# Four graph layers: one inverse root for two norms, index tables read in place, and the last layer's mask and residual rows taken elsewhere

**Profile.** The page is one execution under the profiler, slowest core; times in us unless marked ns, Lnnn a source line. Parts: engine busy times, 40 slices in busy tenths (PEclk is TensorE's granted clock), DMA queues, the critical chain, the costliest instruction groups (busy, mean ns, idle before and its releaser), DMA issues. The chain is left out here.

```text
span 3930.8 us, 60955 instructions
## 1 busy us (share of the span) xinstructions
PE 2835.4 (72%) x15479; PEld 1909.1 (49%) x15479; DVE 3107.7 (79%) x7196; ACT 2649.5 (67%) x6247; POOL 2490.2 (63%) x2371
## 2 busy tenths in 40 slices
PE   3777774577888488888888688888838998878200
PEld 2444442355666366555556444444415776766200
DVE  5999996789999699999999589888867886777200
ACT  3989985477888678787787489888855776222000
POOL 4777772577777566666665567666603444777576
PEclk9999997688887799999999799999968999999655
DMA  3777775699887456565565478777746776999311
GB/s 119 258 243 251 246 242 171 197 268 269 287 284 254 158 184 203 188 197 188 197 195 185 163 245 261 260 245 248 251 143 226 262 260 214 390 394 395 128 44 41
DMA packets 396793, 880.16 MB, mean 224 GB/s; under 512 B 97063, under 2 KB 101784, under 8 KB 396640
## 3 DMA queue, kind: packets, MB, share of 16 engines
q1 hardware_dynamic: 336072, 787.90, 58.0%
q0 software_dynamic: 56448, 88.63, 8.9%
q10 hardware_dynamic: 4152, 2.28, 0.3%
HBM read 499.81 MB, written 381.94 MB: 224 GB/s over the span
## 5 line engine op out<-in xcount | busy, mean ns | idle before, releaser
L647 POOL DMA_INDIRECT l_xin<-t_n,l_index x392 | 451.2, 1151 | 230.7 <-issue 133.9
L647 POOL DMA_INDIRECT l_xin<-in_x_dram,l_index x392 | 446.8, 1140 | 167.3 <-issue 107.9
L647 POOL DMA_INDIRECT l_xin<-t_x,l_index x196 | 212.8, 1086 | 184.0 <-DVE l_index L636 137.7
L1611 POOL DMA_INDIRECT row_map<-edge_row,scat_i x196 | 208.4, 1063 | 161.4 <-POOLq L81 93.9
L2383 POOL DMA_INDIRECT l_xin<-t_n,maps_i x196 | 230.0, 1173 | 88.7 <-issue 48.9
L594 POOL TENSOR_TENSOR l2b_small<-l2b_small,half 128x4 f32<-128x4 f32 x98 | 98.5, 1005 | 291.7 <-DVE l2b_small L582 291.7
L1616 POOL DMA_INDIRECT maps_i<-row_map,ends_i x196 | 218.2, 1113 | 70.8 <-issue 65.2
L2392 POOL DMA_INDIRECT out_dram<-l_res,scat_i x196 | 192.9, 984 | 84.7 <-issue 62.1
L2410 ACT ACTIVATE l_nT<-ps 128x1024 f32<-128x1024 f32 x49 | 50.2, 1024 | 235.9 <-PE ps L2437 235.9
L594 POOL TENSOR_TENSOR l1n_small<-l1n_small,half 128x8 f32<-128x8 f32 x98 | 173.1, 1766 | 28.4 <-DVE l1n_small L582 27.1
L812 ACT ACTIVATE l0n_n<-l0n_u,l0n_small 128x128 f32<-128x128 f32 x392 | 156.0, 480 | 31.8 <-DVE l0n_small L716 31.5
(11 more groups left out here) (394 smaller groups left out, 9681.8 us busy)
## 6 DMA issues: line engine op xcount, KB each, us to landing
l0n_x<-in_x_dram SPq DMA_DIRECT2D x49, 512.0 KB, 5.2
hd_e<-l_hT SPq DMA_DIRECT2D x98, 256.0 KB, 4.8
t_x<-l0n_x SPq DMA_DIRECT2D x49, 512.0 KB
t_n<-l0n_n SPq DMA_DIRECT2D x49, 512.0 KB
l0m_x<-in_x_dram SPq DMA_DIRECT2D x49, 512.0 KB, 7.7
t_x<-l0m_x SPq DMA_DIRECT2D x49, 512.0 KB
t_n<-l0m_n SPq DMA_DIRECT2D x49, 512.0 KB
l1n_n<-t_n SPq DMA_DIRECT2D x49, 512.0 KB
```

Source lines behind the costliest of these rows:

```text
L647: g.indirect_dma_start(out=dst[:, w, :], out_offset=None, in_=table, in_offset=bass.IndirectOffsetOnAxis(ap=index[:, w:w + 1], axis=0), bo ...
L1611: g.indirect_dma_start(out=row_map, out_offset=bass.IndirectOffsetOnAxis(ap=scat_i[:, t:t + 1], axis=0), in_=edge_row[:, t:t + 1], in_offs ...
```

**Old kernel.**

- median of three runs: 3928.48 us
- profiled execution: time, span: 3932.53 us, 3930.8 us
- granted TensorE clock, mean: 0.882
- DVE, PE, ACT, POOL busy: 79%, 72%, 67%, 63% of the span
- DVE busy in 350 to 400, 1150 to 1200, 1550 to 1600 us: 46.62, 47.49, 47.74 of 50 us
- POOL busy in 3750 to 3800 us, all other engines 0: 38.12 of 50 us

**Reference program.**

```python
def reference(x, src, dst, edge_attr_16, edge_attr_64, ...):
    edge_index = jnp.stack([src, dst])
    h = jnp.maximum(_layernorm(x), 0.0)
    x = x + _L0_gnn_ref(h, edge_attr_64, src, dst, Wq, Wk, Wv, We, Wres)   # attention, softmax by dst
    h = jnp.maximum(_layernorm(x), 0.0)
    x = x + _L1_gnn_ref(h, edge_index, edge_attr_16, W, edge_w, b)         # (xw[src] * (attr @ edge_w)) summed by dst
    h = jnp.maximum(_layernorm(x), 0.0)
    x = x + _L2_gnn_ref(h, src, dst, ...)                                  # norm, attention, max-pool gate, norm, elu
    h = jnp.maximum(_layernorm(x), 0.0)
    x = x + _L3_gnn_ref(h, edge_index, W, b)                               # relu of a graph convolution with self loops
    return x
```

**Modification.**

1. In both stages of layer 0 and in layer 1's the tiles of two norms lie side by side in one tile. One step of ScalarE and one of VectorE make the inverse roots of this block's first norm and of the second norm of the block three (nodes) or two (edges) rounds back.
2. The gathers of layer 0's first stage, layer 1's and layer 2's take their indices from the tables themselves. VectorE's copies are gone, and GpSimd's programs there are unrolled (the last layer's was before).
3. In the last layer the edge mask, which came as a row spread over 128 partitions by DMA (256 KB a group), comes as one bf16 row, and a matmul with a row of ones spreads it into PSUM. The residual rows of the edges are loaded and added after the pipeline, beside the scatters, and no longer in it.
4. The offsets are new for some steps of layer 0's first stage and for nearly all steps of its second stage and of the last layer.

```diff
-        def gather(g, dst, table, index, signal, limit):
+        def gather(g, dst, table, ends, k, signal, limit):
             for w in range(EW):
+                c = k * EW + w
                 g.indirect_dma_start(out=dst[:, w, :], out_offset=None, in_=table,
-                                     in_offset=bass.IndirectOffsetOnAxis(ap=index[:, w:w + 1], axis=0),
+                                     in_offset=bass.IndirectOffsetOnAxis(ap=ends[:, c:c + 1], axis=0),
                                      bounds_check=limit, oob_is_err=False).then_inc(signal, 16)
...
+        class JointRoots:
...
+            def place(self, k, h):
+                lane = (h + self.back * k) % U
+                part = slice(self.tiles * k, self.tiles * (k + 1))
+                half_st = slice(self.tiles // 2 * k, self.tiles // 2 * (k + 1))
+                return self.small[lane][:, :, part], self.st[lane][:, half_st, :]
+            def wait_root(self, eng, i, h, k):
+                eng.wait_ge(self.rstd_ready, i * U + h + 1 + self.back * k)
+            def clear(self, v):
+                for lane in range(U):
+                    v.memset(self.small[lane][:, :, :], 1.0)
+                    ins = v.memset(self.st[lane][:, :, :], 0.0)
+                ins.then_inc(self.cleared, 1)
+                v.wait_ge(self.cleared, 1)
+            def guess(self, act, i, h):
+                at, sm = i * U + h + 1, self.small[h]
+                act.wait_ge(self.cleared, 1)
+                act.wait_ge(self.var_ready[0], min(at, self.count) if isinstance(i, int) else at)
+                wait(act, self.var_ready[1], at - self.back)
+                wait(act, self.rows_ready[0], at - U)
+                act.activation(sm[:, LOG, :], sm[:, VAR, :], ACT.Ln).then_inc(self.root_link, 1)
+                act.wait_ge(self.root_link, 2 * at - 1)
+                act.activation(sm[:, GUESS, :], sm[:, LOG, :], ACT.Exp, scale=-0.5).then_inc(self.root_link, 1)
+                act.wait_ge(self.root_link, 2 * at)
+                act.activation(sm[:, SQUARE, :], sm[:, GUESS, :], ACT.Square).then_inc(self.guessed, 1)
+            def refine(self, v, i, h):
+                refine_root(v, self.newton_link, i * U + h + 1, self.small[h], self.st[h], self.guessed, self.rstd_ready)
```

GpSimd in layer 0's first stage (in layer 1's and layer 2's alike):

```diff
-                    g.wait_ge(staged, at)
-                    g.sem_inc(passed, 1)
-                    gather(g, xin[h][:, 0:EW, :], a["x"], index[h][:, 0, :], gathered[h], limit)
+                    gather(g, xin[h][:, 0:EW, :], a["x"], src_i, at - 1, gathered[h], limit)
...
-                pipeline(g, U, AT, groups, {"GATHER": fetch, "GATHER2": fetch_ends})
+                unrolled(g, U, AT, groups, {"GATHER": fetch, "GATHER2": fetch_ends})
```

The offsets of layer 0's second stage:

```diff
-            AT = dict(LOAD=0.694, LOADX=0.124, AGG=0.715, RES=3.085, BACK=3.654, X1=2.687, ST=4.280, N_LOAD=0.445,
-                      N_STATS0=0.623, N_GUESS0=0.541, N_REFINE0=1.442, N_NORM0=1.009, N_TURN0=3.421, N_RELU0=1.645,
-                      N_RES0=3.742, N_X2=2.105, N_ST1=5.072, N_STATS2=3.447, N_GUESS2=3.309, N_REFINE2=4.244,
-                      N_NORM2=4.748, N_ST2=5.704)
+            AT = dict(LOAD=2.531, LOADX=2.734, AGG=4.465, RES=5.713, BACK=6.237, X1=5.738, ST=4.673, N_LOAD=0.758,
+                      N_STATS0=3.594, N_NORM0=2.153, N_TURN0=6.038, N_RELU0=3.023, N_RES0=6.613, N_X2=3.190, N_ST1=6.622,
+                      N_STATS2=6.232, N_NORM2=5.060, N_ST2=7.048, N_GUESS=1.208, N_REFINE=3.878)
```

The last layer:

```diff
-            AT = dict(LOAD=2.035, TURN=1.716, RELU=3.320, AGG=1.058, MM=2.900, OUT=1.933, N_LOADN=1.077, N_LOADX=2.084,
-                      N_TURN=0.444, N_RELU=2.273, N_SUM=1.408, N_OUT=0.778, N_ST=4.317)
+            AT = dict(LOAD=1.166, TURN=0.822, RELU=1.735, AGG=0.354, MM=1.953, OUT=1.324, N_LOADN=0.170, N_LOADX=1.291,
+                      N_TURN=0.362, N_RELU=1.104, N_SUM=1.788, N_OUT=0.357, N_ST=3.637, SAME=1.508)
...
-                    sp.dma_start(same[h][:, :], mask_row(0, g)).then_inc(loaded[h], 16)
-                    sp.dma_start(res[:, g, :].rearrange("p (w c) -> p w c", w=EW), group_rows(x3_e, g)).then_inc(loaded[h], 16)
+                    sp.dma_start(same[h][:, :], same_b[g * EG:(g + 1) * EG].rearrange("(o e) -> o e", o=1)
+                                 ).then_inc(loaded[h], 16)
...
+                for g in range(groups):
+                    wait(sp, res_ready, g + 1 - U)
+                    sp.dma_start(xe[g % U][:, :].rearrange("p (w c) -> p w c", w=EW), group_rows(x3_e, g)
+                                 ).then_inc(xe_loaded[g % U], 16)
...
+                def spread_same(i, h):
+                    at = i * U + h + 1
+                    pe.wait_ge(hT_ready, at)
+                    pe.matmul(bk(2 * (h % 2) + 1), ones3[0:1, :], same[h][:, :], start=True, stop=True
+                              ).then_inc(same_spread, 1)
...
-                    v.tensor_tensor_scan(agg[h % 2][:, :], same[h][:, :], hT[h % 2][:, 0, :], first, ALU.mult, ALU.add
+                    v.tensor_tensor_scan(agg[h % 2][:, :], bk(2 * (h % 2) + 1), hT[h % 2][:, 0, :], first, ALU.mult, ALU.add
                                          ).then_inc(agg_done, 1)
...
-                        ins = v.scalar_tensor_tensor(out=scaled[h % 2][:, w, :], in0=edge_tile(h, 0, w),
+                        ins = v.scalar_tensor_tensor(out=res[:, g, w * C:(w + 1) * C], in0=edge_tile(h, 0, w),
                                                      scalar=dinv[:, g * EW + w:g * EW + w + 1], in1=b3rows[:, :],
                                                      op0=ALU.mult, op1=ALU.add)
                     ins.then_inc(scaled_ready, 1)
-                    v.wait_ge(scaled_ready, at)
-                    v.wait_ge(loaded[h], 48 * (i + 1))
-                    v.scalar_tensor_tensor(out=res[:, g, :], in0=flat(scaled[h % 2]), scalar=0.0, in1=res[:, g, :],
-                                           op0=ALU.max, op1=ALU.add).then_inc(res_ready, 1)
...
+                for g in range(groups):
+                    v.wait_ge(scaled_ready, g + 1)
+                    v.wait_ge(xe_loaded[g % U], 16 * (g // U + 1))
+                    v.scalar_tensor_tensor(out=res[:, g, :], in0=res[:, g, :], scalar=0.0, in1=xe[g % U][:, :],
+                                           op0=ALU.max, op1=ALU.add).then_inc(res_ready, 1)
```

More of the change, by code:

```diff
@@ L87, in wait, with pipeline @@
         eng.wait_ge(sem, value)
-def pipeline(eng, lanes, begins, total, work):
+def pipeline(eng, lanes, begins, total, work, more={}):
     count = -(-total // lanes)
@@ L103, in turn @@
                 at, lane = i + k // lanes, k % lanes
-                if not isinstance(i, int) or 0 <= at and at * lanes + lane < total:
+                if not isinstance(i, int) or 0 <= at and at * lanes + lane < total + more.get(step, 0):
                     work[step](at, lane)
@@ L110, in pipeline @@
         turn(i)
-    for i in range(count - 1, count + 2):
+    for i in range(count - 1, count + (3 if more else 2)):
         turn(i)
@@ L158, in bass_gnn @@
     masks = dram("masks", [2, EP])
+    same_b = dram("same_b", [EP], BF16)
     lin = dram("lin", [5, EP])
@@ L717, in refine_root, with __init__, sem @@
                                    op1=ALU.mult).then_inc(signal, 1)
+        class JointRoots:
+            def __init__(self, phase, name, count, back, tiles, small, st, rows_ready):
+                def sem(n):
+                    return phase.semaphore(f"{name}_{n}")
+                self.count, self.back, self.tiles, self.small, self.st = count, back, tiles, small, st
+                self.rows_ready = rows_ready
+                self.var_ready = [sem(f"var_ready{k}") for k in range(2)]
+                self.root_link, self.guessed, self.newton_link, self.rstd_ready, self.cleared = (
+                    sem(n) for n in ("root_link", "guessed", "newton_link", "rstd_ready", "cleared"))
+            def place(self, k, h):
[24 more added lines that the diff above has]
+                refine_root(v, self.newton_link, i * U + h + 1, self.small[h], self.st[h], self.guessed, self.rstd_ready)
@@ L727, in bass_gnn, with __init__ @@
         class NodeNorms:
-            def __init__(self, name, phase, ctx, first, count, on_pool, sum_on_pe=False):
+            def __init__(self, name, phase, ctx, first, count, sum_on_pe=False):
                 def sem(n):
@@ L739, in ring @@
                     return [sb(f"{name}_{n}{k}", list(shape), F32, ctx) for k in range(depth)]
-                self.first, self.count, self.on_pool, self.sum_on_pe = first, count, on_pool, sum_on_pe
-                self.tiles = W - 1 if on_pool else W
+                self.first, self.count, self.sum_on_pe = first, count, sum_on_pe
                 self.x0, self.x2, self.u = ring("x0", 4), ring("x2", 4), ring("u", 4)
                 self.n0, self.hT0, self.n2 = ring("n0", 2), ring("hT0", 1), ring("n2", 2)
[L745 to L752, removed]
```

(110 more changed lines are left out.)

93 lines of the change are left out of this document (33 added, 60 removed).

**Forecast.** VectorE was taken to bound both layer 0 stages and layer 1's, DMA then GpSimd's scatters the last layer. 65 + 5 + 30 - 8 = 92 us saved gave 3836 us, between 3785 and 3890.

**Outcome.** Change in run time: -4.3%.

The kernel after the change takes 3749.35 us (median of four runs, 3744.62 to 3752.98) against 3921.8 us before (four runs, 3908.74 to 3929.48). The ratio is 0.9571, with a 95% interval of 0.9551 to 0.9591: 172 us faster, not 92. The profiled execution's span went from 3930.8 to 3742.9 us.

The account below looks back on a forecast made before the run.

Parts of the forecast that it names:

- the index copies of layer 2's stage: Layer 2's stage: it only loses index copies and some waits of GpSimd, worth 5 us.
- a sound step: Last layer: with 2.10 MB a round in place of 2.62, DMA alone would take 5.3 us, not 6.65.
- two floors: Last layer: four gathers 5.7 us, TensorE 5.4 plus a 0.4 us matmul; so round near 6.0 us, saving 30.
- One root for two norms, and index copies in VectorE's stages: Layer 0's two stages and layer 1's: refinements 71 us, copies 7 us in two stages; 65 of 78 counted.
- A refinement twice as wide: VectorE's root refinement: sixteen elements wide should cost hardly more than eight, which took 0.48 us.
- Layer 0's second stage: VectorE-bound, but DMA busy 0.80 too and step order new, so the three stages' 78 us count as 65.
- The end: After the last layer: VectorE's residual additions beside the scatters and a later first scatter cost about 8 us.
- The way to a slower kernel: Three stages: joint root waiting for both norms costs 1 us a round, 147 us lost, 3985 us; slower by over 0.5%: 0.03.

**Why the prediction was wrong.**

It forecast 92 us in the right direction; 172 us were measured. By the spans of the profiled executions, 3930.8 and 3742.9 us, 96 us of 188 were missed, and two terms hold 66 and 30 of them.

- **The main cause, and the step that failed worst: the index copies of layer 2's stage.** The prediction said that this stage "only loses index copies and some waits of GpSimd", and put 5 us to it. The stage fell from 653.2 to 582.3 us, by 70.9. A copy takes VectorE 0.07 us from its start to the next, 49 of them 3.4 us; the price was not their length but a ring of waits. VectorE made each copy after the scan of an earlier group, the scan waited for ScalarE's pooled rows, these for TensorE and the gathered rows, and the gathers for the copy. With copies, GpSimd's wait for them and its loop put back in this stage alone the kernel took 3814.73 us against 3749.35; with the copies and the wait but no loop 3818.71; with copies, wait and loop, but the copies made one round earlier, 3759.19. So it is the moment at which the copy comes, and neither its length nor the loop. With the ring open ScalarE sets the pace, at 49.3 of 50 us; before, it was busy 41 to 46 of 50 us through the middle of the stage. The trace of before showed the ring, in these waits from 2240 to 2860 us (us in all, times, longest):

```profile
POOL l_xin L647 <- DVE l_index L640: 73.9, 26, 5.7
PE ps L2021 <- DMA l_xin<-t_n,l_index: 61.0, 18, 5.0
...
DVE l_pm L2067 <- ACT l_pool L2001: 53.9, 18, 4.4
```

- **The last layer: a sound step overruled by two floors that were set too high.** The prediction worked out 5.3 us a round from the bytes, then took 6.0, because a gather with its issue took 1.43 us, four a round 5.7 us, and TensorE, at 5.4 us a round, gains a matmul of 0.4 us. Measured: 260.1 us over 48 steps, 5.42 us a round, so 60.3 us and not 30. With the transfers of the mask and of the residual rows put back into spare buffers, all else as changed, the round was 6.62 us and the kernel 3811.24 us: what was gained came from the bytes. The gathers' mean of 1188 ns was too high a price: in the kernel before GpSimd had time left (34 us of 260 waiting for TensorE), and some gathers took 1.7 to 1.9 us beside a scan of VectorE. After, the mean is 1038 ns, with 0.30 us to the next, 5.4 us a round. And TensorE's added matmul, 385 ns by itself, did not lengthen its round of 5.4 us, as matmuls overlap: after the change their durations add up to 286 us in a stretch of 220. So three limits now stand at 5.4 us a round at once: DMA at a share of 1.03, TensorE and GpSimd without time left. Which of them holds the layer isn't settled. An estimate from the gathers alone: four at 1.00 us, with 0.30 us after each, take 5.2 us, so still fewer bytes would gain little here.
- **One root for two norms, and index copies in VectorE's stages: about right in sum, by luck, as one stage gave more and one nothing.** 65 us were forecast: 27 in layer 0's first stage, 27 in layer 1's, which leaves 11 for layer 0's second stage. Measured were 27.9 in the first and 36.1 in layer 1, and the stretch with the second stage lost 3.2, so 60.8 in all. A refinement twice as wide took 0.51 us where one took 0.48, as forecast. In layer 1 VectorE's busy time fell by 0.50 us a round, 24 us in all (756.80 of 800 us with a round of 17.48 before, 718.93 of 750 with 16.72 after); the rest is less waiting, which the sum had no term for. No run put the second root or these stages' copies back, so their shares aren't shown.
- **Layer 0's second stage: it ends on GpSimd, which the prediction counted as less busy than VectorE.** There GpSimd makes 392 indirect moves for the index table of later stages, from 682.1 to 1263.9 us, and the trace shows it waiting for no other engine. VectorE's last step there ends 565 us after the stage's first transfer, where it took 574 before, so it got 8.5 of those 11 us. But the last store beside GpSimd is issued at 1249.7 us, and layer 1's stage starts only at 1273.7, 9.8 us after GpSimd's last move. Before, GpSimd was done at 1278.3, the last store came at 1291.7 and layer 1's stage started 4.2 us later. This is read from the times alone; no run took GpSimd's moves away. The same 392 moves also took longer, 581.8 us against 564.9; why wasn't followed up. Within the stage TensorE waits 117.9 us for loads of edge rows (22.4 before), and in 750 to 800 us, with DMA busy 0.93, VectorE is busy 32.60 of 50 us; which of the new offsets does that wasn't tried either.
- **The end: 12.1 us lost against 8 forecast.** The first scatter starts 8.0 us after the last sum of rows starts (3466.5 to 3474.45), before 0.3. The 196 scatters take 1006 ns on average where they took 984, 4.3 us in all, beside VectorE's additions.
- The way to a slower kernel, a joint root that holds VectorE and ScalarE up by 1 us a round in three stages, did not come about in the two stages that VectorE bounds: in 350 to 400 us of layer 0's first stage VectorE is busy 47.83 of 50 us, and was 46.62; in layer 1's a round fell by 0.75 us. (Its price of 3985 us is 3928 + 147 - 92, so 3983.)
- The 8.5 us between layer 2's stage and the last layer have no cause here. With the index copies put back in layer 2's stage the stretch took 465.6 us, and 462.2 without the loop, against 461.7 after and 470.2 before, so the copies account for half of it at most.

**What to carry to other kernels.**

A tiny instruction that another engine waits for is priced by where it stands in its engine's order: follow the wait round, and if it comes back to the start, count the ring's stalls, not the instruction. If it must stay, give it a round of lead: that alone gave back 55 of 65 us here. Where a stage runs at the DMA rate, scale its round with the bytes, and take another engine's mean duration as a floor only if that engine never had time to wait. And before a busy share is read as time left, add the engine's fixed gaps between instructions: GpSimd at 38.7 of 50 us was full, and ended a stage whose VectorE share was higher.

**What the runs showed of the hardware.**

An indirect gather that starts while VectorE scans two operands in SBUF takes longer. In the kernel before, a gather's timeline beside VectorE's in the last layer:

```profile
3505.94 1.73 POOL L2383 DMA_INDIRECT l_xin<-t_n,maps_i  x1 [0.30 <-issue]
3507.97 1.00 POOL L2383 DMA_INDIRECT l_xin<-t_n,maps_i  x1 [0.30 <-issue]
...
3505.59 1.28 DVE L2461 TENSOR_TENSOR_SCAN l_agg<-l_same,l_agg,l_hT 128x512 f32<-128x512 f32 x1
```

The gather that starts 0.35 us into the scan takes 1.73 us and ends 0.80 us after it; the next takes 1.00. After the change, with the mask in PSUM, a gather that starts 0.42 us into the scan (3352.93 and 3352.51) takes 1.00. The Trainium skill, "SBUF — State Buffer", section "Who interferes with whom", says that a VectorE instruction with two SBUF inputs contends with a GpSimd instruction that reads SBUF; the trace agrees for a gather, whose indices lie there.

But the longer gathers need not cost anything. With the mask copied to SBUF, so that the scan had two SBUF operands again, the gathers took 1043 ns on average (1038 with the mask in PSUM), and the layer 260.7 us (260.1). The gathers fell into a fixed place in the round, each fourth one meeting only the end of the scan:

```profile
3353.48 1.19 POOL L2365 DMA_INDIRECT l_xin<-t_n,maps_i  x1 [0.31 <-issue]
3354.97 1.00 POOL L2365 DMA_INDIRECT l_xin<-t_n,maps_i  x1 [0.30 <-issue]
...
3352.58 1.28 DVE L2453 TENSOR_TENSOR_SCAN l_agg<-l_keep,l_agg,l_hT 128x512 f32<-128x512 f32 x1 [0.77 <-issue]
```

The scan ends at 3353.86, and the gather that began at 3353.48 is 0.19 us longer than the next.
